# Three reorderings at the start of a four-layer kernel: a large clear, an output projection, and the warm-up

### What is the reference?

```python
# x is [16, 128, 256], cond [16, 256]; four residual layers in a row
x = x + L0(x, cond)       # attention over channels: 16 heads of 8, 256 keys, keys masked by cond, a scalar bias b
x = x + L1(x, cond)       # attention over tokens, 16 heads of 16, RMS norms of x, q and k; returns o + o @ W_out
x = x + L2(x, cond)       # block of a transformer: 16 heads of 128, then a 1024-wide FFN
x = x + L3(cond, x)       # GRU over the 128 tokens, one step after the other

# L0, in its core
att = einsum(Q, K) / sqrt(8) + b[0]
att = softmax(att * m + (1 - m) * -1e30)
y = einsum(att, V)
```

### What was edited?

GpSimd waits for both halves of VectorE's first keys before it clears `vz`; the clear and all that stands behind it on GpSimd move with it. The third product of the warm-up has 256 columns instead of 512. TensorE's list has `out_proj(0)` ahead of `proj_q(1)` and `proj_v(1)`.

```diff
-WARM = 3
+WARM = (512, 512, 256)
...
                 pe.wait_ge(warm_s, 1)
-                for _ in range(WARM):
-                    nc.tensor.matmul(bank(Y_BANK), yraw[:, 0:P], yraw, start=True, stop=True)
+                for n in WARM:
+                    nc.tensor.matmul(bank(Y_BANK, 0, n), yraw[:, 0:P], yraw[:, 0:n], start=True, stop=True)
...
             proj_k(1)
+            out_proj(0)
             proj_q(1)
             proj_v(1)
-            out_proj(0)
             turn_k(1)
...
             pool.wait_ge(padded, 2)
+            pool.wait_ge(k_first, PAIR)
             c.link(nc.gpsimd.memset(vz, 0.0))
```

### Where does the old version spend its time?

One profiled execution on the slowest core, in us unless ns is written; L12 is line 12 of the kernel. 1 busy time (PEld: TensorE's weight loads), 2 busy tenths in 40 slices (PEclk: granted clock), 3 DMA queues, 4 the chain that ended last, 5 costly groups with the idle time before them and its releaser, 6 DMA issues.

```text
span 402.5 us, 18182 instructions; the slowest of 8 cores (400.3 to 402.5 us)
## 1 busy us (share of the span) xinstructions
PE 329.7 (82%) x8130; PEld 256.7 (64%) x8130; DVE 253.5 (63%) x915; ACT 154.7 (38%) x619; POOL 36.4 (9%) x68
## 2 busy tenths in 40 slices
PE   7999999769999999989868888656677676788763
PEld 3677655557888999877656766445455555566653
DVE  6576647554464432247687667767777777777775
ACT  2253555404533424343446444333333333333332
POOL 6300000231021121100012210000000000000000
PEclk9699999999999999999999999999999999999999
DMA  6999323920010000000000000000000000000000
GB/s 152 290 229 306 93 76 80 310 80 2 2 28 2 2 0 2 2 2 6 4 5 3 5 4 4 3 5 4 3 5 3 7 3 3 5 4 3 24 4 11
DMA packets 12819, 17.87 MB, mean 44 GB/s; under 512 B 3459, under 2 KB 8131, under 8 KB 12740
## 3 DMA queue, kind: packets, MB, share of 16 engines
q1 hardware_dynamic: 12148, 16.47, 14.6%
q10 hardware_dynamic: 592, 0.23, 0.2%
HBM read 16.17 MB, written 0.26 MB: 41 GB/s over the span
## 4 chain that ended last, share of the span: by engine, by line
PE 57%; DVE 35%; issue 5%; POOL 1%; ACT 1%; DVEq 0%; ACTq 0%
PE ps L2074 16%; DVE cond_w L2231 8%; DVE cond_w L2236 8%; DVE cond_w L2229 7%; PE ps L1506 7%; DVE cond_w L2239 6%; DVE cond_w L2234 5%; PE ps L445 3%; PE ps L1510 3%; PE ps L1562 3%; PE ps L413 3%; PE ps L461 2%; PE ps L555 2%; PE ps L1547 2%; PE ps L1522 2%
## 5 line engine op out<-in xcount | busy, mean ns | idle before, releaser
L2074 PE MATMUL ps<-w_hh,cond_w 128*2 128x64 f32 (+2 forms) x6144 | 109.9, 219 | 56.6 <-DVE cond_w L2239 54.5
L2074 PEld LDWEIGHTS ps<-w_hh,cond_w 128*2 128x2 f32 (+2 forms) x6144 | 86.2, 87 | 81.1 <-DVE cond_w L2239 80.8
L2155 ACT ACTIVATE cond_w<-cond_w 128x4 f32<-128x4 f32 x128 | 26.6, 207 | 125.7 <-DVE cond_w L2229 125.7
L2229 DVE STREAM_TRANSPOSE cond_w<-ps 128x64 f32<-128x64 f32 x128 | 32.2, 251 | 51.4 <-PE ps L2074 51.3
L2231 DVE STREAM_TRANSPOSE cond_w<-ps 128x64 f32<-128x64 f32 x128 | 38.2, 298 | 0.0
L2236 DVE STREAM_TRANSPOSE cond_w<-cond_w 128x64 f32<-128x64 f32 x128 | 37.5, 293 | 0.2 <-ACT cond_w L2157 0.2
L2069 PE MATMUL ps<-gi,window 128*128 128x128 f32 (+1 forms) x188 | 33.4, 300 | 0.0
L1506 PE MATMUL ps<-work,big 128*128 128x128 f32 x256 | 30.8, 276 | 1.7 <-DVE cond_w L1166 0.8
L2159 ACT ACTIVATE cond_w<-cond_w 128x8 f32<-128x8 f32 x128 | 26.7, 209 | 13.1
L1506 PEld LDWEIGHTS ps<-work,big 128*128 128x128 f32 x256 | 29.7, 192 | 2.7 <-issue 1.5
L2157 ACT ACTIVATE cond_w<-ps 128x64 f32<-128x64 f32 x128 | 28.6, 223 | 0.2 <-PE ps L2074 0.2
(11 more groups left out here) (221 smaller groups left out, 429.6 us busy)
## 6 DMA issues: line engine op xcount, KB each, us to landing
big<-in_L_cond_qkv_w SPq DMA_DIRECT2D x8, 768.0 KB, 10.8
ring<-in_L_cond_out_w SPq DMA_DIRECT2D x1, 2048.0 KB, 11.2
ring<-in_L_cond_ffn_w SPq DMA_DIRECT2D x2, 1024.0 KB, 13.7
cond_w<-in_L_cond_ada_w SPq DMA_DIRECT2D x1, 1536.0 KB, 9.5
w_qkv<-in_L_cond_W_qkv SPq DMA_DIRECT2D x1, 768.0 KB, 8.2
w_ih<-in_L_cond_W_ih SPq DMA_DIRECT2D x1, 768.0 KB, 12.2
w_hh<-in_L_cond_W_hh SPq DMA_DIRECT2D x4, 192.0 KB, 8.2
cond_w<-in_L_cond_W_emb SPq DMA_DIRECT2D x1, 512.0 KB, 4.9
```

The costliest lines, as they stand in the source:

```text
L2074: return nc.tensor.matmul(m.ps[SLAB * j:SLAB * j + B * (place(t)[1] + 1), s.at(g, t), 0:w.free_size()], state, w, tile_position=(0, SLAB * ...
L2229: v.transpose(spread(s.r_cols), s.bank(s.R, t)).then_inc(s.r_turned, 1)
```

### What were the times without the change?

| | us |
|---|---|
| median of 3 runs | 408.81 (405.21 to 426.49) |
| profiled execution, its time | 404.2 |
| its span, slowest core | 402.5 (the others 400.3 to 402.0) |
| TensorE busy in the span | 329.7 |
| VectorE busy | 253.5 |
| ScalarE busy | 154.7 |
| GpSimd busy | 36.4 |

### What did the forecast say?

It took TensorE as nearly solid up to the recurrence, so the early gain should reach the end: 1.4 + 0.3 + 1.2 = 2.9 us. From undisturbed times of 404.2 to 408.8 us it predicted 404.0 us, range 400.0 to 408.0.

### What happened to the run time?

Faster: a run takes 0.65% less time than it did.

| | before | changed |
|---|---|---|
| median of 19 runs, us | 403.94 | 401.59 |
| lowest run, us | 403.33 | 400.40 |
| profiled executions: slowest core, us | 402.5 | 399.9 |
| profiled executions: fastest core, us | 400.3 | 398.1 |

The ratio is 0.9935 with a 95% interval of 0.9906 to 0.9965 (disturbed runs are left out of it): the change makes the kernel 0.65% faster, which is within 2%. Both kernels were run 19 times; the 408.81 us that were known of the kernel before are the median of its first three runs.

A forecast was written before the change was run, and what follows sets the result against it.

The forecast's parts named there:

- 1.4 us off the path: TensorE's idle time before the key projection, waiting for the bias row, should go with the clear behind the first keys: 1.4 us.
- At most 0.4 us: Warm-up at the start, 256 columns (0.83 us) fewer: at most 0.4 us of it shortens the path; 0.3 in the sum.
- Half a chance of about 2.5 us: Granted clock of 0.52 for 7.0 us after the early idle time: half a chance of gaining about 2.5 us, counted 1.2.
- Moving it ahead gains nothing: First row's output projection, begun at 78.55 us: the next step also needs GpSimd, in a power until 81.06 us; counted 0.
- The shorter warm-up no longer raises the clock: Rival at the start: first projections run at half speed for longer, costing more than the gap gave, about 410 us; slower: 0.03.

The follow-up runs named there:

- run 19: No label of a run, only words of "Both kernels were run 19 times": the kernel before and the changed kernel, medians 403.94 and 401.59 us.

### Why was the prediction right, and the step that it missed?

The prediction was 404.0 us with a range of 400.0 to 408.0 us, from a gain of 2.9 us; measured were 401.59 us, 2.35 us less than before. Direction and size of the gain held, in part by luck: one of its terms was priced for a stretch that seven of eight cores did not have in the profiled execution, another, counted as nothing, was worth 0.4 to 1.9 us on those seven. The point itself came out 2.4 us too high, as much as the whole gain, because it started from three runs of the kernel before: 404.0 + 2.9 is 406.9 us, and 19 runs had a median of 403.94 us. The range, 8 us wide, covered that.

**Main cause.** GpSimd's clear of 1.81 us, of the space for the first layer's values, no longer runs beside VectorE's one-row bias operation. With the two side by side this operation, on one row of 256 elements, took 1.82 us, with the clear behind the first keys 0.28 us. VectorE's first keys come 3.3 us behind the padded weights (the weights that ScalarE pads for the first projection) instead of 4.8 us, 1.5 us earlier, and TensorE's idle time goes (0.54 to 1.86 us over the cores before, at most 0.34 us after). Behind such an idle time, of 1.43 us, one core of the kernel before had run 6.8 us at half clock. With this one wait added and nothing else, the kernel took 402.65 us against 405.51, ratio 0.9925 (0.9887 to 0.9964). The Trainium skill, page "SBUF — State Buffer", section "Who interferes with whom", says that VectorE's `tensor_scalar` can use a port pair that GpSimd also uses, and that whichever starts later then blocks for the whole of the other's instruction. The traces agree: VectorE's operation, issued 0.13 us behind the clear, ended 0.14 us behind it.

**"1.4 us off the path"**, the idle time ahead of the first key projection: right, 1.53 us measured. It also reached the end: cores without a half-clock stretch (but for the last microseconds) took 399.6 to 400.1 us with the clear in its old place (measured with the output projection alone moved), and 398.1 to 399.1 us in the changed kernel.

**"At most 0.4 us" for the shorter warm-up**, 0.3 in the sum: not to be seen in the time. With the long warm-up put back, cores without a stretch took 398.2 to 399.4 us, against 398.1 to 399.1 us; on most cores the first keys came as early, and on two cores whose clock rose late 0.3 us later in one case and not at all in the other.

**"Half a chance of about 2.5 us" for the granted clock near 10 us**: the mechanism was right, the size per core too. A core with this stretch takes 2.4 us more between first keys and the maxima of the eleventh head (12.6 us instead of 10.2). But the profile that the price was read from is of the one core of eight that had it. The others had none there, and the slowest of them took 402.0 us, so taking away this stretch alone would have left 0.5 us in that execution, not 2.5. Over many executions it weighs more: the slowest core of the kernel before varied from 401.7 to 407.4 us in 31 of them, and in 20 of these it was at 402.6 us or more; with the clear alone moved it stayed between 400.5 and 401.0 us in nine of ten. In the traces every core that took 402.2 us or more had a stretch near 10 us, and no core below that had one; that this holds for the executions without a trace is inferred. In the profiled executions the slowest core went from 402.5 to 399.9 us: 0.3 us are weights that landed earlier, 1.5 us the clear, and 0.8 us the difference of two stretches, the 2.4 us near 10 us before and the 1.6 us near 40 us after.

**"Moving it ahead gains nothing", counted as 0**, for the first row's output projection, now ahead of the second row's query and value projections: this is the step that failed. The direct part was right: from GpSimd's power to row 1's output projection the undisturbed distance is 37.07 us with either order. What I left out is that the move divides TensorE's idle time around 77 to 79 us. With the old order seven of eight cores fell to half clock near 80 us for 3.4 or 6.8 us, which cost 0.4 to 1.9 us on each; with the new order none did, and with the move made alone none did either. Put back in the changed kernel, seven of eight fell again. Two idle-filling products in that place, together with one near 8 us, took both kinds of stretch away without moving any work, and gave 0.9931 (0.9893 to 0.9969). Over all eight traced kernels, 20 of 24 cores with the old order and nothing filled in fell near 80 us, and none of the 40 others. In the time the part of the move alone was not resolved: 405.86 against 405.06 us, ratio 0.9982 (0.9926 to 1.0037), and in its trace two cores fell near 10 us.

**"The shorter warm-up no longer raises the clock", about 410 us**, was the strongest way to the other side. It did not come so: the clock rose between 4.42 and 7.64 us on the cores of the changed kernel, and between 4.91 and 7.68 us with the long warm-up put back. Still, the danger was real in another form: with the output projection moved and the clear in its old place the kernel took 405.86 us with the long warm-up and 410.66 us with the shorter one. TensorE's wait for the bias row was 0.56 to 1.58 us in the first and 1.11 to 1.86 us in the second, and two and four of eight cores fell near 10 us, two of the four for 23.9 us. The parts do not add: the 256 columns fewer cost nothing that the time shows with the clear moved, and 4 to 5 us without. Even with the clear moved, three cores (of 32 in four traced kernels) fell near 10 us, all with weights that landed 2 to 3 us late, at 7.80 to 8.67 us, after 1.16 to 2.56 us of idle time; one of them had the long warm-up, fell for 23.9 us and took 410.1 us.

**Left open:** what, beside the idle time, decides on which core the clock falls. Near 8 us three cores of the kernel before were idle for 1.64 to 1.86 us and kept their clock. Near 40 us TensorE is idle for 0.65 or 0.66 us, with and without the change, on cores that fall and on cores that don't. Two cores of the changed kernel fell there, two with the long warm-up put back, one each with the clear alone, with the idle times filled and (at 43.5 us) with the clear back in its old place, none of the kernel before; a core of the changed kernel that fell and one that didn't had the same 3.54 us of work ahead of it. The Trainium skill, page "TensorE: Matmul & The Clock Gate", section "Part 1: The HAM clock gate", calls what watches TensorE's activity "free-running": it doesn't start anew with a kernel. The traces agree that cores differ in this (in the kernel before the clock rose at 4.97 us on core 2 and at 6.33 us on core 0, in the midst of the same warm-up). Whether that alone decides near 10 or near 40 us wasn't tested. That the whole change is faster than the clear alone is read from cores and lowest runs only.

### What carries over to other kernels?

Ask of an idle time of TensorE not only whether it lies on the path, but what the granted clock does behind it: a reorder that saves nothing by its durations can still keep the clock up, and products that nobody reads can do the same. With a metric that takes the slowest of eight cores, read the stretches of all cores before pricing one that the page shows; the page is of one core, and a part that helps seven cores may not show until the eighth is helped too. And measure a small part of a change both with and without the others: 256 columns fewer in the warm-up cost nothing or 4 to 5 us, by what stood next to them. When a one-row operation on VectorE takes six times its usual time, look at what GpSimd started just before it.

### What did the runs show of the hardware that was not expected?

- A half-clock stretch lasted 3.4 or 6.8 us in most cases, 10.2 us on two cores, and 23.9 us on three, where TensorE was busy for 23.15 us of it.
- In one execution of one program, 1.43 us of idle time near 8 us was followed by a fall of the clock on one core, and 1.64 to 1.86 us by none on three others. With the clear alone moved, 1.92 us followed by 0.82 us of idle time near 79 us brought the clock down on six cores and not on two.
- A stretch of 6.8 us at half clock cost 2.2 to 2.4 us near 10 us and 1.5 to 1.9 us near 80 us, one of 23.9 us from 9.3 us on cost 9.2 us, and one of 3.4 us cost 1.6 us near 40 us but 0.4 to 0.7 us near 80 us, where TensorE would partly have waited anyway.
